# Graph-attention block: end fetches, node stage and mix in eight parts of the nodes

**Profiler page.** How to read it: one execution, slowest core, us unless ns; L and a number is a source line. 1 busy time by engine, 2 the same in 40 slices (tenths; PEclk the granted TensorE clock), 3 DMA queues, 4 the chain that set the end, 5 groups by cost and what they waited for, 6 DMA issues and landing times.

```text
span 5030.2 us, 85406 instructions
## 1 busy us (share of the span) xinstructions
PE 2825.9 (56%) x31264; PEld 1745.5 (35%) x31264; DVE 3353.7 (67%) x6725; ACT 1475.2 (29%) x3910; POOL 1972.7 (39%) x1949
## 2 busy tenths in 40 slices
PE   0001111179877589867798777988750587770043
PEld 0001111157532377422686225863230233330033
DVE  9999999978758678577687576775845311111088
ACT  0000000056530166410575203763010344440000
POOL 0000000025326145123377777730007777777740
PEclk9997555599887599875799866998755798885565
DMA  4991000111111300000311113000033333332065
GB/s 159 382 382 65 0 0 0 50 24 35 29 26 24 75 17 19 5 1 1 60 22 10 19 19 56 5 4 1 1 49 93 85 90 97 97 85 58 10 197 167
DMA packets 316108, 316.78 MB, mean 63 GB/s; under 512 B 134188, under 2 KB 234232, under 8 KB 306520
## 3 DMA queue, kind: packets, MB, share of 16 engines
q1 hardware_dynamic: 174152, 197.77, 12.0%
q10 hardware_dynamic: 78480, 81.54, 5.7%
q0 software_dynamic: 63104, 32.48, 4.5%
HBM read 110.74 MB, written 209.22 MB: 64 GB/s over the span
## 4 chain that ended last, share of the span: by engine, by line
PE 32%; DVE 27%; POOL 15%; DVEq 11%; issue 8%; ACT 4%; DMA 2%; ACTq 0%; POOLq 0%; SPq 0%
POOL SA_ L1044 10%; DVE SA_ L1471 5%; PE PSB L384 3%; DVE SA_ L1461 3%; PE PSB L698 3%; PE PSB L680 3%; POOL SA_ L1054 2%; PE PSB L368 2%; PE PSB L354 2%; ACT PRX L305 2%; PE PSB L538 2%; DVEq L1562 2%; PE PSB L526 2%; DVE SA_ L602 2%; PE PSB L394 2%
## 5 line engine op out<-in xcount | busy, mean ns | idle before, releaser
L912 POOL DMA_INDIRECT SA_<-s_SK,BLKI x256 | 293.1, 1145 | 1426.3 <-DVE BLKI L1619 1025.5
L1023 POOL DMA_INDIRECT SA_<-s_T,GIX x512 | 507.4, 991 | 163.3 <-issue 154.8
L1044 POOL DMA_INDIRECT SA_<-s_T,GIX x512 | 507.8, 992 | 156.1 <-issue 156.1
L1585 PE MATMUL PSB<-ident,SA_ 128*128 128x128 f32 x448 | 81.6, 363 | 858.3 <-DVE SA_ L1552 596.5
L305 ACT ACTIVATE PRX<-PSB,MX 128x144 f32<-128x144 f32 x1024 | 375.3, 379 | 271.5 <-DVE MX L224 271.3
L1012 POOL DMA_INDIRECT s_AEXP<-fill,SIX x256 | 268.1, 1047 | 348.7 <-DVE SA_ L599 254.6
L1585 PEld LDWEIGHTS PSB<-ident,SA_ 128*128 128x128 f32 x448 | 76.0, 195 | 863.6 <-DVE SA_ L1552 600.1
L1493 ACT ACTIVATE SA_<-PSB 128x256 f32<-128x256 f32 x112 | 42.9, 383 | 894.9 <-PE PSB L1585 892.7
L1292 PE MATMUL PSB<-VPAD,EH 128*128 128x512 f32 x512 | 245.0, 632 | 97.4 <-ACT SA_ L1276 96.8
L384 PE MATMUL PSB<-ident,PRX 128*72 128x128 f32 x2048 | 280.0, 281 | 27.4 <-DVE PRX L230 27.2
L599 DVE TENSOR_TENSOR SA_<-PSB,VPAD 128x512 f32<-128x512 f32 x288 | 194.3, 684 | 112.4 <-PE PSB L698 112.4
(11 more groups left out here) (423 smaller groups left out, 7386.7 us busy)
## 6 DMA issues: line engine op xcount, KB each, us to landing
s_R<-zero SPq DMA_DIRECT2D x384, 256.0 KB, 3.1
s_Y<-VPAD ACTq DMA_DIRECT2D x32, 1024.0 KB, 4.4
s_AEXP<-zero SPq DMA_DIRECT2D x64, 256.0 KB, 3.1
SA_<-s_T,GIX POOLq DMA_INDIRECT x1024
SB_<-s_Y SPq DMA_DIRECT2D x16, 1024.0 KB, 5.3
SA_<-s_Y SPq DMA_DIRECT2D x16, 1024.0 KB, 7.2
s_R<-XPAD ACTq DMA_DIRECT2D x16, 768.0 KB, 3.9
VPAD<-s_TNT ACTq DMA_DIRECT2D x33, 256.0 KB, 4.6
```

What stands on the lines that cost most here:

```text
L912: pool.indirect_dma_start(out=m.SI[:,o*BLK:(o+1)*BLK],out_offset=None,in_=d["SK"],in_offset=IOA(ap=m.BLKI[:,c,t:t+1],axis=0)).then_inc(n.l ...
L1023: pool.indirect_dma_start(out=n.GA[:,s,c,:],out_offset=None,in_=d["T0"],in_offset=IOA(ap=n.GIX[s][:,c:c+1],axis=0)).then_inc(n.gath[s],16)
L1044: pool.indirect_dma_start(out=n.GF[:,s,c,:],out_offset=None,in_=d["T1"],in_offset=IOA(ap=n.GIX[s][:,c:c+1],axis=0)).then_inc(n.gath[s],16)
```

**Timings so far.**

| | us |
|---|---|
| time, median of 3 runs (5006.42 to 5031.05) | 5026.43 |
| profiled execution, its own time | 5031.74 |
| profiled execution, span | 5030.2 |
| VectorE busy (share of the span) | 3353.7 (67%) |
| GpSimd busy | 1972.7 (39%) |
| TensorE busy | 2825.9 (56%) |

**Computes.**

```python
e = leaky_relu(a_src[src] + a_dst[dst], negative_slope=0.2)
e_max = segment_max(e, dst, num_segments=M)
ee = exp(e - e_max[dst]); denom = segment_sum(ee, dst, num_segments=M)
msg = h[src] * (ee / (denom[dst] + 1e-16))[:, :, None]
agg = segment_sum(msg, dst, num_segments=M).reshape(M, 16) + b_gat
scores = layernorm(agg, ln_gamma, ln_beta).reshape(M, 4, 4).mean(1)
topk_s, topk_i = top_k(scores, 2); w = softmax(topk_s)
for ei in range(4):
    g = where(topk_i == ei, w, 0.0).sum(-1)
    out = out + g[..., None] * (gelu(x @ W1[ei] + b1[ei]) @ W2[ei] + b2[ei])
t = t + out
```

**Modification.** The nodes go in NQ = 8 parts of NH = 16 tiles. GpSimd issues the near fetches up to tile 56, and then part by part: the near fetches still missing for the part, then its 16 far ones. Each part has a semaphore of its own (six of them are ones whose earlier use has ended, so their counts start from an offset). `node_dve`, `node_act`, `mix_dve` and `mix_act` run eight times, on 16 tiles and on 4 chunks (one turn of the loop). The load of TBN keeps its two halves.

```diff
-NCK=NODES//512; MIX=4; NH=NODES//128//2; TMP0=8192; EPI=(0,8); NEAR=4
+NCK=NODES//512; MIX=4; NQ=8; NH=NODES//128//NQ; TMP0=8192; EPI=(0,8); NEAR=4
...
-    ...; n.re_g=[sem(f"re_g{h}") for h in range(2)]
+    ...; n.re_g=[(sem(f"re_g{h}"),0) for h in range(2)]+[(x,16*NT) for x in (n.last_ld[0],n.last_ld[1],n.gb_ld,n.ad_sc[0],n.ad_sc[1])]+[(n.d0_g,32)]
...
     def ends(g,lo,hi):
         for t in range(lo,hi):
-            pool.indirect_dma_start(out=n.RE[g][:,t,:],...).then_inc(n.re_g[t//NH],16)
+            pool.indirect_dma_start(out=n.RE[g][:,t,:],...).then_inc(n.re_g[t//NH][0],16)
...
     first_patch(1)
-    ends(0,48,NT)
+    ends(0,48,56)
     pool.wait_ge(n.fo_st,32); pool.wait_ge(n.y_st,16*NCK+1); pool.wait_ge(n.moe_in[0],8*NCK+16)
-    ends(1,0,NT)
+    done=56
+    for q in range(NQ):
+        if (q+1)*NH>done: ends(0,done,(q+1)*NH); done=(q+1)*NH
+        ends(1,q*NH,(q+1)*NH)
...
-    dve.wait_ge(n.re_g[h],2*16*NH)
+    dve.wait_ge(n.re_g[h][0],n.re_g[h][1]+2*16*NH)
...
 def mix_dve(dve,n,PSB,h):
-    k=NCK//MIX//2
+    k=NCK//MIX//NQ
...
-            for h in range(2): node_dve(dve,n,m.SA,h); mix_dve(dve,n,PSB,h)
+            for h in range(NQ): node_dve(dve,n,m.SA,h); mix_dve(dve,n,PSB,h)
...
-            for h in range(2): node_act(act,n,m.SA,h); mix_act(act,n,out,m.tick,h)
+            for h in range(NQ): node_act(act,n,m.SA,h); mix_act(act,n,out,m.tick,h)
```

More of the change, by code:

```diff
@@ L796, in declare_nodes @@
     n.d0_st, n.fw_rdy, n.fw_exp = [sem(s) for s in ("d0_st", "fw_rdy", "fw_exp",)]; n.ga_st=[sem(f"ga_st{i}") for i in range(2)]; n.ga_ld=[sem(f"ga_ld{i}") for i in range(2)]; n.nst=[sem(f"nst{i}") for i in range(2)]
-    n.cr_dve, n.cr_pe, n.cr_act, n.tbn_ld = [sem(s) for s in ("cr_dve", "cr_pe", "cr_act", "tbn_ld",)]; n.re_g=[sem(f"re_g{h}") for h in range(2)]
+    n.cr_dve, n.cr_pe, n.cr_act, n.tbn_ld = [sem(s) for s in ("cr_dve", "cr_pe", "cr_act", "tbn_ld",)]; n.re_g=[(sem(f"re_g{h}"),0) for h in range(2)]+[(x,16*NT) for x in (n.last_ld[0],n.last_ld[1],n.gb_ld,n.ad_sc[0],n.ad_sc[1])]+[(n.d0_g,32)]
     n.nd_dve, n.nd_act = [sem(s) for s in ("nd_dve", "nd_act",)]
@@ L1053, in ends @@
         for t in range(lo,hi):
-            pool.indirect_dma_start(out=n.RE[g][:,t,:],out_offset=None,in_=d[f"R{g}"],in_offset=IOA(ap=n.EIX[g][:,t:t+1],axis=0)).then_inc(n.re_g[t//NH],16)
+            pool.indirect_dma_start(out=n.RE[g][:,t,:],out_offset=None,in_=d[f"R{g}"],in_offset=IOA(ap=n.EIX[g][:,t:t+1],axis=0)).then_inc(n.re_g[t//NH][0],16)
     gather(0,0); first_end(0)
@@ L1098, in edges_sync @@
     for g in range(2):
-        sp.dma_start(n.TBN[:,g*NH:(g+1)*NH,:],d[f"T{g}"].rearrange("(t p) c -> p t c",p=P)).then_inc(n.tbn_ld,16)
+        sp.dma_start(n.TBN[:,g*(NT//2):(g+1)*(NT//2),:],d[f"T{g}"].rearrange("(t p) c -> p t c",p=P)).then_inc(n.tbn_ld,16)
     for t,k in ((n.BG,"b_gat"),(n.GM,"gamma"),(n.BT,"beta")):
@@ L1332, in mix_act @@
 def mix_act(act,n,out,tick,h):
-    o=out.rearrange("(t p) c -> p t c",p=P); k=NCK//MIX//2
+    o=out.rearrange("(t p) c -> p t c",p=P); k=NCK//MIX//NQ
     with act.Fori(h*k,(h+1)*k) as i:
@@ L1337, in mix_act @@
             act.dma_start(o[:,bass.ds((i*MIX+s)*4,4),:],n.X3C[s]).then_inc(n.mix_out[s],16)
-    if h:
+    if h==NQ-1:
         for s in range(MIX): act.wait_ge(n.mix_out[s],NCK//MIX*16)
```

**Estimate beforehand.** In the last stage VectorE was taken to be bound first by GpSimd's fetches, then by itself. 150 us of earlier start less 93 us of fixed cost gave 57 us sooner, 5026 - 57 = about 4970 us, range 4945 to 5000.

**After the run.** The kernel now needs 1.5% less time.

| | before | after |
|---|---|---|
| time, median us (runs) | 5023.35 (4 runs, 5006.42 to 5031.05) | 4944.72 (4 runs, 4932.47 to 4967.59) |
| profiled execution, its own time / span | 5031.74 / 5030.2 | 4951.75 / 4950.2 |
| GpSimd slot after the 56th near fetch | 4598.36 | 4592.19 |
| from that slot to the end | 431.8 | 358.0 |

The ratio of the mean times is 0.9853 (95% interval 0.9807 to 0.99), which is 74 us; by the medians the kernel became 79 us faster, where 57 were forecast. The last stage alone became 73.8 us shorter. The slot from which it is counted is the moment at which GpSimd issues the first fetch whose place changed (of the changed code only seven short VectorE operations ran before it). Stage times are therefore counted from that slot.

What follows compares the result with a forecast made beforehand.

Steps and rivals of the forecast that it cites:

- The earlier start: Last stage, VectorE: with far fetches moved forward, the first node stage begins near 4619.5, 150 us earlier.
- The fixed cost of smaller node parts: VectorE's node stage: 15.5 of a half's 48 us don't shrink; eight parts pay them six times more, 93 us.
- some 100 short operations: VectorE's node stage: these, with drains and three exchanges with ScalarE, make up the 15.5 us that don't shrink.
- The fetches stay ahead: GpSimd in the last stage: a part's fetches take 20 us early, 40 later, against 44 us of VectorE.
- The mix at 20.4 us for four chunks: VectorE's mix in each part: 20.4 us of the part's 44, from 5.1 us a chunk before the change.
- The way to a slower kernel: VectorE's node part hardly shrinks, 33 us; a part takes 53.5 us, the end comes about 5050; chance of slower 0.05.

**Why the prediction was right, and which term was mis-sized.**

The direction and the mechanism held; the gain was forecast at 57 us and came out at 79, so that the 4944.7 us lie just under the low end of the range, 4945. Taken from the GpSimd slot after the 56th near fetch, the first one that got another fetch, the last stage went from 431.8 to 358.0 us, 73.8 less, and these are its terms.

- **The earlier start, forecast as 150 us, held.** VectorE's first node stage started 171.0 us after that slot before, and 21.1 after (4592.19 to 4613.27), because 72 near and 48 far fetches no longer stand ahead of it, at 1.25 us each. This is the main cause of the outcome, and it was shown: eight parts with the old order of the fetches took 447.1 us from the slot, 89 more than with the new one.
- **The fixed cost of smaller node parts, forecast as 93 us, held.** The forecast split the 48 us of a node stage of 64 tiles into 32.5 that go with the nodes and 15.5 that don't, so 23.6 for 16 tiles. A part measured 23.2 us; all node parts together went from 92.6 to 184.8 us, 92.2 more. With four parts in the new order the split refitted to these 23.2 us (14.9 fixed, 33.1 with the nodes) gave the end within 2 us: 332.8 measured, 331 worked out before. The forecast's "some 100 short operations" in a node stage are 75 by the traces, which its sum doesn't use. The price of an operation behind it is what the Trainium skill has in "VectorE: DVE Perf Modes", section "The TRN2 errata — SBUF-src ops pay a fixed extra latency per instruction": (N+151)/0.96 ns for a float32 tensor_tensor add on N elements a partition. The traces agree, with 1226 ns at 1024, 425 at 256 and 226 at 64, against 1224, 424 and 224; single columns out of four at 64 and 16 elements took more, 272 and 191 against 224 and 174.
- **"The fetches stay ahead" held.** Of eight parts only the first waits for a fetch (54.1 us). With two parts in the new order the second one waited 35.2 us, and the stage took 388.2: the order alone is worth 44 of the 74 us.
- **The mix at 20.4 us for four chunks was mis-sized: this step failed.** The forecast carried the 5.1 us a chunk of the kernel before over to the parts. Four chunks took 18.5 us, and all mixes went from 165.2 to 148.8 us, 16.3 less, which is nearly the whole difference between the 57 forecast and the 73.8 measured. Two things were overlooked. With one turn per part the loop's addresses became constants, and 512 register instructions of 57 ns left VectorE's queue; put back into seven of the eight mixes, they cost 10.4 us of the stage, 8.8 of them within the mixes, which is an estimated 10 for all eight. And 6.1 us of waits for TensorE's transposes went away. With the registers put back these waits stayed away, which is why they are a cause of their own. They go with the number of chunks in a mix: two parts (16 chunks) had 7.3 us of them, four parts (8 chunks) 6.3, and all three kernels with eight parts (4 chunks) none. That the node stage between two mixes gives DMA and TensorE time to fill the four buffers and both halves of PSUM is the reading of this; no run changed the buffers by themselves.
- **The way to a slower kernel** (a node part that hardly shrinks, 33 us) didn't come about: it measured 23.2.

The terms sum: 149.9 less, 92.2 more, 16.3 less, and 0.2 more after the last mix give 73.8 less. The two profiled executions differ by 80.0 us, and the other 6.2 lie ahead of the slot, in a stretch whose end scatters by 34 us (4568 to 4602) between the kernels profiled, though none of them changes its fetches. Whether the 5 us by which the medians differ more than the stage come from there is not shown; the means of the four executions differ by 73.7 us.

**What to carry to other kernels.**

When one engine feeds another item by item, order the feed so that the first part of the consumer is complete early; without that, splitting the consumer only adds cost (here 15 us). Then choose the number of parts by the sum of the first part's wait and the fixed cost of all: here the stage took 388 us with two parts, 333 with four and 358 with eight (whole times 4974, 4927 and 4945, the last two not far enough apart to be sure of by themselves), since a part costs 15 us whatever its size and each doubling of their number saves less wait (90.9, 41.0 and 21.1 us to the first part). When a loop of the old kernel is carried into a sum, read which of its idle times belong to the loop itself: a split can take them away, or bring them.

**What was not expected of the hardware.**

A register instruction of 57 ns ahead of every operation of the mix doesn't hide entirely behind operations of 343 ns: in the first mix groups of four stood 1.23 us apart on the mean with them and 1.16 without, with 0.17 us idle at the start of many groups. And the fetches noticed VectorE only at times: beside the first node stage of the kernel before they stood 1.38 us apart (34 of them, 4769.54 to 4814.97) instead of 1.25, and beside the mix that followed 1.25 again. Over the whole stage nothing of that is left: all 200 were issued in 192 us of busy time in the kernel after and in 193 before.
